# Eight-core two-layer transformer: layer 0's order of work changed, causal mask moved from TensorE to VectorE

## The chip, the cores and the metric

One Trainium2 chip, all 8 cores, one program launched once. Each core has TensorE (PE), VectorE (DVE), ScalarE (ACT), GpSimd (POOL) and SyncE (SP), which issues the DMAs. The metric is device microseconds of the slowest core. Three runs of the kernel before gave 601.37, 598.88 and 601.74 us (median 601.37).

## What is computed

Two transformer layers on 2048 tokens of width 256, in float32 inputs and outputs. Layer 0 is linear attention (elu(q)+1, elu(k)+1, 16 heads of 16), then a gated unit with 2:4 sparsity. Layer 1 is causal softmax attention and a mixture of experts. Cut to what matters here:

```python
# layer 0, attention
qp = elu(q) + 1; kp = elu(k) + 1
kv = einsum('bhsd,bhse->bhde', kp, v)
z = einsum('bhsd,bhd->bhs', qp, kp.sum(axis=2))[..., None]
attn = einsum('bhsd,bhde->bhse', qp, kv) / (z + EPS)
# layer 0, gated unit: of each 4 hidden values the 2 largest are kept
h = silu(x @ w_gate) * (x @ w_up)
y = keep_2_of_4(h) @ w_down
# layer 1, attention
logits = einsum('bhtd,bhds->bhts', q, k) * scale
weights = softmax(logits + triu(-inf, k=1))
```

## The kernel before, in words

Every product of two float32 matrices is made of three float32r products: each operand is split into a high part (ScalarE copies it, the `_hi` functions) and a low part (VectorE or GpSimd subtracts, the `_lo` functions); `PARTS` names the three pairs.

**Layer 0** (function `layer0`). All cores compute all 2048 tokens. After the projections of queries and keys the tokens go through the gated unit in four chunks of 512 (`n` = 0 to 3), each with 8 units `gate_up(n, i)` of 12 matmuls of 512 columns (line 381). For a unit, ScalarE makes the silu (607), VectorE the product (`member`, 880), ScalarE the magnitude (615). When four units are there, VectorE makes `compare` (885), `count` (896, 899) and `keep` (905), ScalarE `kept_hi` (623), VectorE `kept_lo` (913), and TensorE `down(n, s)`: 48 matmuls (401). Between the units of a chunk stand `spread(n)` (denominators to all columns, 467; VectorE divides, 918), `project(n - 1)` (414), and for the chunk before: sums and norm (VectorE `second_sums` 928 and `second_scale` 935, ScalarE `root` 574 and `second_normed` 634), `second_turn` (8 transposes, 476; `turned_hi` 639, `turned_lo` 940) and `second_queries` (489; `query_hi` 644, `query_lo` 945). In chunk 0 also the small products that make the attention's matrices: `key_token_sum` (346), `key_sum` (423), `denominators` (430), `values` (441, 445), `outer_weights` (455). After chunk 3 the keys are folded (`key_fold`, 501; `key_hi` 659, `key_lo` 950), the last `down` and the last turn follow.

The order on each engine is written out by hand, and each engine takes its list in order; semaphores tie the lists together. PSUM banks 2 to 7 are a ring of three pairs: the list `uses` gives the order in which units, spreads, turns, queries and key folds take a pair, and `bank_free` makes TensorE wait until the use three places before has been read out. SP copies the core's own rows out of each finished chunk (`own_rows`, four DMAs, line 263), and `second_normed(n)`, which overwrites those rows, waits for `own_in`.

**Attention of layer 1** (`attention_and_outputs`). 16 steps; a step makes up to 2048 columns of scores (`scores`, 1323), then 16 transposes (`turn`, 1341) and 48 matmuls with the tokens (`values`, 1353). VectorE takes the maxima (`maximum`, 1647), ScalarE the exponentials (`exp`, 1504). The causal mask is a matmul in bfloat16 of the identity by the mask (line 1327, and 1089 for the first), added to the last 128 columns of each of the 32 sections' scores. Step i + 1's scores are issued before step i's turns; the scores of a bank wait for the exponentials that read it (`ex_rdy`). The last stage is the output projections and the experts (1413 to 1445).

Of the kernel before, what the change touches and what calls it, by code (L numbers as in the profile page):

```python
# [5 lines left out]
F32 = mybir.dt.float32  # L6
# [64 lines left out]
def build(nc, d, ctab, out):  # L71

    with ExitStack() as top:
# [6 lines left out]
        def two_typed(stack, name, shape):  # L80
# [16 lines left out]
            "s_ps": sem("t_s_ps"), "c_bf": sem("t_c_bf"),  # L97
        }
        with nc.sbuf_tensor("bd", [P, P], F32, side="left") as m["bd"]:
            pass  # L100
        m["czb"], m["idb"] = [sbuf(top, n, [P, P], BF16) for n in ("czb", "idb")]
# [13 lines left out]
def layer0(nc, d, m, sem, sbuf, two_typed):  # L115
# [20 lines left out]
    uses += [("key", 0, 0), ("key", 0, 1), ("key", 1, 0), ("key", 1, 1), ("key", 2, 0), ("key", 2, 1), ("query", L, 0),  # L136
# [8 lines left out]
    with ExitStack() as st:  # L145
        def left(name, shape, dt):
# [8 lines left out]
        bd, czb, idb = m["bd"], m["czb"], m["idb"]  # L155
        causal = bo[:, 0:P]
# [33 lines left out]
        zr = bkv  # L190
# [12 lines left out]
        wk_in = [sem(f"a_wk_in{k}") for k in range(2)]  # L203
        (id_in, b_in, c_in, st_rdy, var_rdy, sqrt_rdy, rstd_rdy, nb_rdy, w_hi, w_lo, xn_rdy, bo_add, xT_ps, xh_rdy, xl_rdy, q_ps, k_ps,
# [3 lines left out]
         wk_hi, wk_lo, qk_ps, qk_hi, qk_lo, causal_in) = [sem("a_" + s) for s in (  # L208
# [4 lines left out]
             "wk_hi wk_lo qk_ps qk_hi qk_lo causal_in").split()]  # L213
# [34 lines left out]
        with nc.Block() as block:  # L248
            @block.sync
            def _(sp):  # L250
# [9 lines left out]
                def own_rows(n):  # L260
                    sp.wait_ge(o_add, n + 1)
                    for j in range(n * TC, (n + 1) * TC):
                        sp.dma_start(resid[(j % HG) * R:(j % HG + 1) * R, j // HG, :], acc[0:P:CORES, j, :]).then_inc(own_in, 16)
# [24 lines left out]
                sp.wait_ge(bo_add, NCH)  # L288
                sp.dma_start(causal, d["causal"]).then_inc(causal_in, 16)
# [14 lines left out]
                sp.wait_ge(own_in, 16 * NT)  # L304

            @block.tensor
            def _(pe):
# [110 lines left out]
                def key_sum():  # L418
                    pe.wait_ge(ksum_rdy, L)
                    pe.wait_ge(kz_rdy, 1)  # L420
# [139 lines left out]
                pe.wait_ge(m["c_bf"], 2)  # L560
# [5 lines left out]
            def _(act):  # L566
# [129 lines left out]
                silu(0, 0)  # L696
                act.wait_ge(kx_ps, NCH)
                nc.scalar.activation(kxh, ps[:, 0, :].rearrange("p (k d) -> p k d", k=KT), ACT.Copy).then_inc(kx_hi, 1)
                silu(0, 1)
                magnitude(0, 0)  # L700
                silu(0, 2)
                magnitude(0, 1)
# [3 lines left out]
                magnitude(0, 2)  # L706
                magnitude(0, 3)
                act.wait_ge(z_ps, 2)
                nc.scalar.activation(zr[:], ps[:, 1, :], ACT.Identity, bias=eps[:, 0:1]).then_inc(z_eps, 1)
                act.wait_ge(mo_ps, 1)  # L710
                nc.scalar.activation(moh.rearrange("p k o -> p (k o)"), ps[:, 0, :], ACT.Copy).then_inc(mo_hi, 1)
                silu(0, 4)
                silu(0, 5)
                kept_hi(0, 0)
                magnitude(0, 4)
# [3 lines left out]
                act.wait_ge(z_rdy, 1)  # L719
                nc.scalar.activation(zrh, zr[:], ACT.Copy).then_inc(zr_hi, 1)  # L720
# [3 lines left out]
                for n in range(1, NCH):  # L724
                    if n >= 2:
                        query_hi(n - 2)
                    silu(n, 0)
# [13 lines left out]
                    second_normed(n - 1)  # L741
# [12 lines left out]
                act.wait_ge(causal_in, 16)  # L754
                nc.scalar.activation(czb[:], causal, ACT.Copy).then_inc(m["c_bf"], 1)
                nc.scalar.activation(idb[:], ident[:], ACT.Copy).then_inc(m["c_bf"], 1)
# [20 lines left out]
            def _(pool):  # L777
# [20 lines left out]
                output_bias(0)  # L798
                output_bias(1)
# [5 lines left out]
                output_bias(2)  # L805
# [3 lines left out]
                output_bias(3)  # L809
                weights_lo(8)  # L810
                key_sums(3)
                weights_lo(9)
                pool.wait_ge(wq_hi, 1)
# [1100 lines left out]
```

## Time and profile before

| | |
|---|---|
| runs | 601.37, 598.88, 601.74 us; median 601.37 |
| profiled execution | 604.19 us, span of its slowest core (core 3) 601.2 us |
| spans of cores 0 to 7 | 594.6, 591.5, 597.6, 601.2, 590.4, 592.9, 588.8, 596.1 us |
| TensorE's mean granted clock, cores 0 to 7 | 0.985, 0.983, 0.947, 0.941, 0.988, 0.985, 0.991, 0.979 |
| busy, core 3 | PE 573.9 (95%), DVE 346.4 (58%), ACT 293.4 (49%), POOL 122.6 (20%) |
| attention's first scores in core 3 / core 6 | 282.94 / 271.43 us |

The page describes one execution on its slowest core. The span runs from the first to the last instruction; the execution's own time is 3.0 us more. Busy PE is modelled (a matmul's end overlaps the next one's start), so the distance from start to start is what a matmul costs in a row of them.

### The profile page before, as it was taken

What the parts mean: (1) busy time and instruction counts of PE and PEld (TensorE: products, weight loads), DVE (VectorE), ACT (ScalarE), POOL (GpSimd) and SP (SyncE); (2) the same over time, 40 slices, a digit from 0 to 9 for tenths busy, and PEclk for the clock granted to TensorE, in tenths of its full rate; (3) what the DMA queues carried; (4) which work ended last, traced back from release to release, by engine and by line L of the source; (5) the groups of instructions that cost most, each with busy time, mean ns of one, the idle gap of its engine ahead of it and who ended that gap; (6) DMA issues with size and microseconds to landing.
All of it is one profiled execution on the core that took longest, in us unless ns stands there. A gap on an engine that the chain in (4) does not pass through costs nothing.

```text
span 601.2 us, 9549 instructions; the slowest of 8 cores (588.8 to 601.2 us)
## 1 busy us (share of the span) xinstructions
PE 573.9 (95%) x3686; PEld 517.8 (86%) x3686; DVE 346.4 (58%) x715; ACT 293.4 (49%) x553; POOL 122.6 (20%) x68
## 2 busy tenths in 40 slices
PE   3899999999999999788999999999999999999998
PEld 2788778798898897787899999999999999999997
DVE  5963149878768877956544445545544444523653
ACT  2665424327327328546444444443445444576662
POOL 0347800000000000013902000000000000089890
PEclk9988788788888999989999999999999999999999
DMA  7322000000001001110401100000001001257950
GB/s 235 89 87 72 5 1 0 1 2 4 1 1 40 2 0 40 36 39 4 128 1 36 35 1 2 1 2 1 1 0 38 1 1 54 72 156 198 276 170 17
DMA packets 13902, 27.78 MB, mean 46 GB/s; under 512 B 2449, under 2 KB 7074, under 8 KB 13858
## 3 DMA queue, kind: packets, MB, share of 16 engines
q1 hardware_dynamic: 13858, 27.18, 15.4%
q8 instruction: 29, 0.48, 0.3%
q14 instruction: 15, 0.12, 0.1%
HBM read 26.63 MB, written 0.28 MB: 45 GB/s over the span
## 4 chain that ended last, share of the span: by engine, by line
PE 45%; POOL 4%; DMA 2%; ACT 1%; issue 0%; DVE 0%; SPq 0%; DVEq 0%; POOLq 0%
PE ps L1353 16%; PE ps L1323 16%; PE ps L1341 5%; PE ps L1435 3%; PE ps L1445 2%; POOL w0l L1640 2%; POOL acc_r L1640 2%; DMA cst<-ctab 1%; PE ps L1361 1%; DMA estg<-in_wo 1%; ACT w0h L1538 1%; PE ps L1327 0%; PE ps L1399 0%; PE ps L1373 0%; ACT xTh L1542 0%
## 5 line engine op out<-in xcount | busy, mean ns | idle before, releaser
L1647 DVE TENSOR_REDUCE mx<-ps 128x1 f32<-128x1024 f32 (+7 forms) x48 | 42.5, 910 | 104.4 <-PE ps L1323 99.9
L1353 PE MATMUL ps<-room_r,w0h 128*128 128x256 f32 x272 | 78.2, 288 | 0.0
L1353 PE MATMUL ps<-room_r,w0l 128*128 128x256 f32 x272 | 76.9, 283 | 0.0
L1353 PE MATMUL ps<-acc_r,w0h 128*128 128x256 f32 x272 | 76.9, 283 | 0.0
L1640 POOL TENSOR_TENSOR w0l<-estg,w0h 128x1024 fp32r<-128x1024 f32 (+1 forms) x14 | 29.6, 2133 | 222.4 <-ACT w0h L1538 222.4
L1511 ACT ACTIVATE w0h<-ps 128x512 fp32r<-128x512 f32 x68 | 37.3, 596 | 60.9 <-PE ps L1341 60.7
L1504 ACT ACTIVATE qp_f<-ps,nb 128x1024 f32<-128x1024 f32 (+7 forms) x48 | 41.1, 864 | 42.2 <-DVE nb L1657 34.0
L381 PE MATMUL ps<-xTh,w0h 128*128 128x512 f32 x128 | 56.5, 442 | 1.4 <-DVE hh_f L880 1.1
L401 PE MATMUL ps<-w0h,room_r 128*128 128x256 f32 x256 | 52.1, 302 | 3.4 <-DVE room_r L913 3.4
L381 PE MATMUL ps<-xTl,w0h 128*128 128x512 f32 x128 | 54.9, 429 | 0.0
L381 PE MATMUL ps<-xTh,w0l 128*128 128x512 f32 x128 | 54.8, 428 | 0.0
L1323 PE MATMUL ps<-xTh,room_r 128*128 128x512 f32 (+2 forms) x160 | 50.9, 377 | 1.8 <-PEq L248 1.8
L1353 PEld LDWEIGHTS ps<-room_r,w0h 128*128 128x128 f32 x272 | 52.2, 192 | 0.0
L1353 PEld LDWEIGHTS ps<-acc_r,w0h 128*128 128x128 f32 x272 | 52.1, 191 | 0.0
L1353 PEld LDWEIGHTS ps<-room_r,w0l 128*128 128x128 f32 x272 | 52.0, 191 | 0.0
L1677 DVE TENSOR_TENSOR w0l<-ps,w0h 128x512 fp32r<-128x512 f32 x68 | 43.8, 684 | 13.8 <-ACT w0h L1511 13.8
L401 PEld LDWEIGHTS ps<-w0h,room_r 128*128 128x128 f32 x256 | 44.7, 213 | 4.2 <-issue 4.1
L796 POOL TENSOR_TENSOR hh_r<-hh_f,hh_r 128x1024 fp32r<-128x1024 f32 x2 | 4.8, 2395 | 183.0 <-ACT hh_r L653 183.0
L401 PE MATMUL ps<-w0l,room_r 128*128 128x256 f32 x128 | 38.5, 300 | 0.0
L1341 PE MATMUL ps<-ident,qp_f 128*128 128x128 f32 x272 | 35.9, 273 | 0.8 <-DVE w0l L1677 0.6
L1341 PEld LDWEIGHTS ps<-ident,qp_f 128*128 128x128 f32 x272 | 31.2, 140 | 5.1 <-issue 2.0
L381 PEld LDWEIGHTS ps<-xTh,w0h 128*128 128x128 f32 x128 | 27.6, 216 | 8.6 <-DVE hh_f L880 1.6
(282 smaller groups left out, 1508.4 us busy)
## 6 DMA issues: line engine op xcount, KB each, us to landing
qp_f<-in_wexp SPq DMA_DIRECT2D x16, 384.0 KB, 4.4
estg<-in_wexp SPq DMA_DIRECT2D x9, 384.0 KB, 5.0
room_f<-in_w SPq DMA_DIRECT2D x6, 512.0 KB, 3.5
estg<-in_wv SPq DMA_DIRECT2D x4, 512.0 KB, 7.7
estg<-in_wo SPq DMA_DIRECT2D x4, 512.0 KB, 4.7
acc_f<-in_x SPq DMA_DIRECT2D x3, 512.0 KB, 9.4
room_f<-in_w SPq DMA_DIRECT2D x4, 256.0 KB, 6.4
ksum_f<-in_wk SPq DMA_DIRECT2D x2, 512.0 KB, 4.7
```

The costliest lines, as they stand in the source:

```text
L381: e = nc.tensor.matmul(ps[:, pair("gate", n, i) + g, :], w[a][:, o:o + P], x[b][:, k, cols(n)], start=c == 0, stop=c == 5)
L401: e = nc.tensor.matmul(ps[:, t // 2, (t % 2) * D:(t % 2 + 1) * D], hs[a][:, j, t * P:(t + 1) * P], w[b][:, o:o + D], start=s == 0 and t % ...
L1323: e = nc.tensor.matmul(flat(a, a + w), place(qk[x], j, g)[:, k, :], xT[y][:, k, tok:tok + w], start=n == 0, stop=n == 5 and not ends, skip ...
L1341: e = nc.tensor.transpose(ps[:, turned(c), k * P:(k + 1) * P], pr[i % 2][:, t * P:(t + 1) * P], ident[:])
L1353: e = nc.tensor.matmul(ps[:, 6 + u % 2, 0:D], pt[a][:, t, :], xn[b][:, t - at, :], start=t == at and k == 0, stop=t == at + j and k == 2)
L1435: e = nc.tensor.matmul(ps[:, bank(u), z * OWN:(z + 1) * OWN], ring[a][u % RING][:, c + k * P:c + (k + 1) * P], xo[b][:, k, :], start=i == ...
L1445: e = nc.tensor.matmul(ps[:, Y + t, 0:D], hp[a][:, u % HSLOTS, t * P:(t + 1) * P], ring[b][u % RING][:, W2:W2 + D], start=False, stop=u == ...
L1504: nc.scalar.activation(pr[i % 2][:, a:b], flat(a, b), ACT.Exp, bias=nb[:, i % 2, k:k + 1], scale=SCALE, accum_out=rs[:, i, x:x + 1]).then_ ...
L1511: nc.scalar.activation(pth[:, c * TC:(c + 1) * TC, :], ps[:, turned(c), :].rearrange("p (t x) -> p t x", x=P), ACT.Copy).then_inc(pt_hi, 1)
L1640: nc.gpsimd.tensor_tensor(b, staged(k), a.bitcast(F32), ALU.subtract).then_inc(w_lo, 1)
L1647: nc.vector.tensor_reduce(mx[:, i % 2, x:x + 1], flat(a, b), AX.X, ALU.max).then_inc(mx_rdy, 1)
L1677: nc.vector.tensor_tensor(ptl[:, c * TC:(c + 1) * TC, :], ps[:, turned(c), :].rearrange("p (t x) -> p t x", x=P), pth[:, c * TC:(c + 1) * ...
```

## The change

It reorders layer 0's lists on all engines and moves the causal mask.

- Chunk 0: `gate_up(0, 1)` ahead of `key_token_sum(3)`, `denominators` ahead of `values`, `spread(0)` and `gate_up(1, 0)` ahead of `down(0, 0)`; the reciprocal and the low parts of the attention's matrices ahead of `compare(0)`.
- `second_turn(n - 1)` behind `down(n, 0)` instead of ahead of it; `second_queries(n - 1)` behind the next chunk's first unit, and that of chunk 2 between `key_fold(0, 1)` and `down(L, 1)`.
- ScalarE: `second_normed(n - 1)` behind the whole chunk's silus and magnitudes; both first `key_weights_hi` behind it. VectorE: `turned_lo` between `compare` and `count`, `query_lo` behind the next `member`.
- GpSimd: `output_bias` for all chunks behind the weights' low parts; the last `key_sums` becomes a VectorE addition.
- The last chunk's own-rows DMAs get a semaphore each.
- The mask stays in float32 in SBUF (its DMA waits for `kvm_rdy`), the 32 mask matmuls and the two ScalarE copies for them go, and VectorE adds the mask in PSUM ahead of the maximum.

```diff
@@ layer0: order of the bank pairs
             uses.append(("gate", n, i))
+            if i == 0 and n >= 2:
+                uses.append(("query", n - 2, 0))
             if i == (1 if n else 7):
                 uses.append(("spread", n, 0))
         if n:
-            uses += [("turn", n - 1, 0), ("query", n - 1, 0)]
+            uses.append(("turn", n - 1, 0))
...
@@ sync
-                        sp.dma_start(resid[...], acc[0:P:CORES, j, :]).then_inc(own_in, 16)
+                        sp.dma_start(resid[...], acc[0:P:CORES, j, :]).then_inc(
+                            own_in if n < L else own_last[j % TC], 16)
...
@@ tensor
                 gate_up(0, 0)
+                gate_up(0, 1)
                 key_token_sum(3)
-                gate_up(0, 1)
                 key_sum()
                 gate_up(0, 2)
+                denominators()
                 values()
                 gate_up(0, 3)
-                denominators()
                 outer_weights()
...
+                spread(0)
+                gate_up(1, 0)
                 down(0, 0)
-                spread(0)
                 for n in range(1, NCH):
-                    gate_up(n, 0)
+                    if n >= 2:
+                        gate_up(n, 0)
+                    if n >= 2:
+                        second_queries(n - 2)
                     gate_up(n, 1)
...
+                    down(n, 0)
                     second_turn(n - 1)
-                    down(n, 0)
-                    second_queries(n - 1)
                 project(L)
                 key_fold(0, 0)
                 key_fold(0, 1)
+                second_queries(L - 1)
                 down(L, 1)
...
@@ scalar, second_normed
-                    act.wait_ge(own_in, 16 * TC * (n + 1))
+                    if n < L:
+                        act.wait_ge(own_in, 16 * TC * (n + 1))
                     for t in range(n * TC, (n + 1) * TC):
+                        if n == L:
+                            act.wait_ge(own_last[t % TC], 16)
...
@@ scalar, the chunk loop
                     if n >= 2:
+                        turned_hi(n - 2)
+                    silu(n, 0)
+                    if n >= 2:
                         query_hi(n - 2)
-                    silu(n, 0)
...
                     silu(n, 5)
-                    second_normed(n - 1)
                     magnitude(n, 4)
                     silu(n, 6)
                     magnitude(n, 5)
-                    if n == L:
-                        key_weights_hi(0)
                     silu(n, 7)
                     magnitude(n, 6)
-                    turned_hi(n - 1)
                     magnitude(n, 7)
+                    second_normed(n - 1)
+                key_weights_hi(0)
+                key_weights_hi(1)
+                turned_hi(L - 1)
+                kept_hi(L, 1)
                 query_hi(L - 1)
-                key_weights_hi(1)
-                kept_hi(L, 1)
...
@@ vector, chunk 0 and the chunk loop
+                dve.wait_ge(ksum_rdy, L - 1)
+                nc.vector.tensor_tensor(ksum[:], ksum[:], kf[L % 2], ALU.add).then_inc(ksum_rdy, 1)
...
                 member(0, 3)
+                dve.wait_ge(zr_hi, 1)
+                nc.vector.tensor_tensor(zrl, zr, zrh.bitcast(F32), ALU.subtract).then_inc(zr_lo, 1)
+                dve.wait_ge(mo_hi, 1)
+                nc.vector.tensor_tensor(mol..., ps[:, 0, :], moh..., ALU.subtract).then_inc(mo_lo, 1)
                 compare(0)
...
                     if n >= 2:
                         compare(g)
+                        turned_lo(n - 2)
                         count(g)
+                    member(n, 0)
+                    if n >= 2:
                         query_lo(n - 2)
-                    member(n, 0)
...
@@ scores
                                 e = nc.tensor.matmul(flat(a, a + w), place(qk[x], j, g)[:, k, :], xT[y][:, k, tok:tok + w],
-                                                     start=n == 0, stop=n == 5 and not ends, skip_group_check=True)
+                                                     start=n == 0, stop=n == 5, skip_group_check=True)
-                        if ends:
-                            e = nc.tensor.matmul(flat(b - P, b), idb[:], czb[:], start=False, stop=True, skip_group_check=True)
...
@@ maximum
                     dve.wait_ge(s_ps, 2 * i + a // PAIR + 1)
+                    u, j, g, at = STEP_SECS[i][k]
+                    if b == (at + j + 1) * P:
+                        nc.vector.tensor_tensor(flat(b - P, b), flat(b - P, b), causal[:], ALU.add).then_inc(masked, 1)
+                        dve.wait_ge(masked, u + 1)
                     nc.vector.tensor_reduce(mx[:, i % 2, x:x + 1], flat(a, b), AX.X, ALU.max).then_inc(mx_rdy, 1)
```

## Rows read from the trace of the kernel before

**Rows 1.** Cores: span and mean granted TensorE clock
```profile
core 3: 601.2 us, clock 0.941
```

**Rows 2.** Windows, core 3: us, busy of PE, PEld, DVE, ACT, POOL, PEclk, DMA share, GB/s
```profile
120.00:140.00 20.00, 20.00 (x113) 18.23 (x113) 16.35 (x33) 7.38 (x12) 0.00 (x0) 0.81 0.01 3
240.00:260.00 20.00, 16.73 (x116) 16.07 (x116) 17.54 (x29) 11.25 (x20) 4.08 (x2) 0.91 0.09 27
400.00:450.00 50.00, 50.00 (x351) 45.51 (x350) 26.00 (x58) 20.80 (x47) 0.00 (x0) 1.00 0.00 1
```

**Rows 3.** Windows, core 0, same columns
```profile
120.00:140.00 20.00, 20.00 (x124) 17.98 (x123) 17.24 (x33) 8.51 (x14) 0.00 (x0) 1.00 0.01 3
```

**Rows 4.** Waits of PE, core 3: total us, times, longest
```profile
PE ps L476 <- ACT acc_f L634: 2.3, 5, 1.4
```

**Rows 5.** Waits of PE, core 6: total us, times, longest
```profile
PE ps L346 <- DVE room_f L868: 4.8, 2, 2.4
PE ps L401 <- DVE room_r L913: 4.5, 2, 3.0
PE ps L476 <- ACT acc_f L634: 3.7, 11, 1.4
PE ps L381 <- DVE hh_f L880: 1.8, 1, 1.8
```

**Rows 6.** Timeline of PE, core 3, one step's scores: start us, us, instruction
```profile
322.06 0.28 PE L1323 MATMUL ps<-xTh,w0l 128*128 128x256 f32 x1
322.18 0.23 PE L1327 MATMUL ps<-czb,idb 128*128 128x128 bf16 x1
322.22 0.42 PE L1323 MATMUL ps<-xTh,w0h 128*128 128x384 f32 x1
322.48 0.34 PE L1323 MATMUL ps<-xTl,w0h 128*128 128x384 f32 x1
322.65 0.34 PE L1323 MATMUL ps<-xTh,w0l 128*128 128x384 f32 x1
```

**Rows 7.** One line's instructions, core 3: ns min/median/max, first and last start
```profile
L1006 DVE TENSOR_TENSOR room_f<-ps,bd x2: 281/286/292, 79.3 to 79.5; 128x128 f32<-128x128 f32 x2
```

**Rows 8.** Timelines of ACT and PE, core 3: last exponential, next step's first scores
```profile
353.46 1.11 ACT L1504 ACTIVATE qp_f<-ps,nb 128x1024 f32<-128x1024 f32 x1
...
356.98 0.40 PE L1323 MATMUL ps<-xTh,w0h 128*128 128x512 f32 x1
```

**Rows 9.** Timelines of DVE, ACT and PE, core 3, end of chunk 3
```profile
237.21 0.69 DVE L880 TENSOR_TENSOR room_f<-sg_f,ps 128x512 f32<-128x512 f32 x1 [1.41 <-ACT sg_f L607]
239.73 0.69 DVE L880 TENSOR_TENSOR room_f<-sg_f,ps 128x512 f32<-128x512 f32 x1 [1.83 <-ACT sg_f L607]
240.73 1.29 DVE L940 TENSOR_TENSOR xTl<-ps,xTh 128x512 fp32r<-128x512 f32 x2 [0.32 <-ACT xTh L639]
...
238.15 1.06 ACT L653 ACTIVATE hh_r<-hh_f 128x1024 fp32r<-128x1024 f32 x1 [0.45 <-DMA hh_f<-in_wk]
...
254.51 0.36 PE L401 MATMUL ps<-w0h,room_r 128*128 128x256 f32 x1 [3.27 <-DVE room_r L913]
```

**Rows 10.** Last norm, core 3: timelines of DVE and ACT, and the own-rows DMAs
```profile
265.79 0.16 DVE L935 SCALAR_TENSOR_TENSOR nb<-mv,rstd 128x4 f32<-128x4 f32 x1
...
266.95 2.07 ACT L634 ACTIVATE acc_f<-acc_f,nb,rstd 128x256 f32<-128x256 f32 x4 [1.40 <-DMA resid<-acc_f]
...
L263 SPq DMA_DIRECT2D resid<-acc_f x16: 492/574/590, 137.8 to 265.0; - x16
```

**Rows 11.** Timelines of DVE and PE, core 3, chunk 0 into chunk 1
```profile
83.98 3.50 DVE L885 TENSOR_TENSOR room_f<-room_f 128x1536 bf16<-128x1536 f32 x3 [0.76 <-ACT room_f L615]
98.26 0.69 DVE L880 TENSOR_TENSOR room_f<-sg_f,ps 128x512 f32<-128x512 f32 x1
...
98.50 0.39 PE L401 MATMUL ps<-w0h,room_r 128*128 128x256 f32 x1 [0.17 <-DVE room_r L913]
115.34 0.79 PE L381 MATMUL ps<-xTh,w0h 128*128 128x512 f32 x1 [1.13 <-DVE hh_f L880]
```

More of the change, by code:

```diff
@@ L96, in build @@
             "ps": top.enter_context(nc.psum_tensor("ps", [P, 8, CH], F32)),
-            "s_ps": sem("t_s_ps"), "c_bf": sem("t_c_bf"),
+            "s_ps": sem("t_s_ps"), "causal_in": sem("t_causal_in"),
         }
-        with nc.sbuf_tensor("bd", [P, P], F32, side="left") as m["bd"]:
-            pass
-        m["czb"], m["idb"] = [sbuf(top, n, [P, P], BF16) for n in ("czb", "idb")]
+        m["causal"] = sbuf(top, "bd", [P, P], F32)
         for name, shape in (("qp", [P, KT, T]), ("acc", [P, NT, D]), ("room", [P, ROOM])):
@@ L134, in layer0 @@
         if n:
-            uses += [("turn", n - 1, 0), ("query", n - 1, 0)]
-    uses += [("key", 0, 0), ("key", 0, 1), ("key", 1, 0), ("key", 1, 1), ("key", 2, 0), ("key", 2, 1), ("query", L, 0),
+            uses.append(("turn", n - 1, 0))
+    uses += [("key", 0, 0), ("key", 0, 1), ("query", L - 1, 0), ("key", 1, 0), ("key", 1, 1), ("key", 2, 0), ("key", 2, 1), ("query", L, 0),
              ("key", L, 0), ("key", L, 1)]
@@ L203, in layer0 @@
         wk_in = [sem(f"a_wk_in{k}") for k in range(2)]
+        own_last = [sem(f"a_own_last{k}") for k in range(TC)]
         (id_in, b_in, c_in, st_rdy, var_rdy, sqrt_rdy, rstd_rdy, nb_rdy, w_hi, w_lo, xn_rdy, bo_add, xT_ps, xh_rdy, xl_rdy, q_ps, k_ps,
@@ L207, in layer0 @@
          zr_hi, zr_lo, zb_ps, at_rdy, at_hi, at_lo, p_ps, own_in, n2_rdy, t2_ps, t2_hi, t2_lo, wq_in, wq_hi, wq_lo, q2_ps, q2_hi, q2_lo,
-         wk_hi, wk_lo, qk_ps, qk_hi, qk_lo, causal_in) = [sem("a_" + s) for s in (
+         wk_hi, wk_lo, qk_ps, qk_hi, qk_lo) = [sem("a_" + s) for s in (
              "id_in b_in c_in st_rdy var_rdy sqrt_rdy rstd_rdy nb_rdy w_hi w_lo xn_rdy bo_add xT_ps xh_rdy xl_rdy q_ps k_ps "
@@ L212, in layer0 @@
              "zr_hi zr_lo zb_ps at_rdy at_hi at_lo p_ps own_in n2_rdy t2_ps t2_hi t2_lo wq_in wq_hi wq_lo q2_ps q2_hi q2_lo "
-             "wk_hi wk_lo qk_ps qk_hi qk_lo causal_in").split()]
+             "wk_hi wk_lo qk_ps qk_hi qk_lo").split()]
         def cols(n):
@@ L303, in _ @@
                 wk_load(3)
-                sp.wait_ge(own_in, 16 * NT)
+                sp.wait_ge(own_in, 16 * TC * L)
+                for k in range(TC):
+                    sp.wait_ge(own_last[k], 16)
             @block.tensor
@@ L696, in _ @@
                 silu(0, 0)
+                silu(0, 1)
                 act.wait_ge(kx_ps, NCH)
                 nc.scalar.activation(kxh, ps[:, 0, :].rearrange("p (k d) -> p k d", k=KT), ACT.Copy).then_inc(kx_hi, 1)
-                silu(0, 1)
                 magnitude(0, 0)
+                magnitude(0, 1)
                 silu(0, 2)
-                magnitude(0, 1)
+                act.wait_ge(z_ps, 2)
+                nc.scalar.activation(zr, ps[:, 1, :], ACT.Identity, bias=eps[:, 0:1]).then_inc(z_eps, 1)
+                magnitude(0, 2)
                 act.wait_ge(kvm_rdy, KT)
@@ L705, in _ @@
                 silu(0, 3)
-                magnitude(0, 2)
                 magnitude(0, 3)
-                act.wait_ge(z_ps, 2)
-                nc.scalar.activation(zr[:], ps[:, 1, :], ACT.Identity, bias=eps[:, 0:1]).then_inc(z_eps, 1)
                 act.wait_ge(mo_ps, 1)
                 nc.scalar.activation(moh.rearrange("p k o -> p (k o)"), ps[:, 0, :], ACT.Copy).then_inc(mo_hi, 1)
+                act.wait_ge(z_rdy, 1)
+                nc.scalar.activation(zrh, zr, ACT.Copy).then_inc(zr_hi, 1)
                 silu(0, 4)
                 silu(0, 5)
+                magnitude(0, 4)
                 kept_hi(0, 0)
-                magnitude(0, 4)
                 silu(0, 6)
@@ L808, in _ @@
                 weights_lo(7)
-                output_bias(3)
                 weights_lo(8)
-                key_sums(3)
                 weights_lo(9)
+                for n in range(NCH):
+                    output_bias(n)
                 pool.wait_ge(wq_hi, 1)
@@ L990, in _ @@
                 key_features(L)
+                dve.wait_ge(kf_rdy, NCH)
+                dve.wait_ge(ksum_rdy, L - 1)
+                nc.vector.tensor_tensor(ksum[:], ksum[:], kf[L % 2], ALU.add).then_inc(ksum_rdy, 1)
                 member(0, 0)
+                member(0, 1)
                 dve.wait_ge(kx_hi, 1)
@@ L995, in _ @@
                 nc.vector.memset(kz, 0.0).then_inc(kz_rdy, 1)
-                member(0, 1)
                 dve.wait_ge(c_in, 64)
@@ L1002, in _ @@
                 member(0, 2)
+                dve.wait_ge(z_eps, 1)
+                nc.vector.reciprocal(zr, zr).then_inc(z_rdy, 1)
                 dve.wait_ge(kvT_ps, 1)
@@ L1014, in _ @@
                 member(0, 5)
[L1015 to L1017 removed]
                 kept_lo(0)
                 member(0, 6)
[L1020 to L1021 removed]
                 member(0, 7)
[L1023 to L1024 removed]
+                divide(0)
                 compare(1)
                 count(1)
[L1027 removed]
                 divided_lo(0)
@@ L1052, in _ @@
                     member(n, 7)
-                    turned_lo(n - 1)
                 g = 2 * NCH - 1
@@ L1056, in _ @@
                 count(g)
-                query_lo(L - 1)
+                turned_lo(L - 1)
                 keep(g)
@@ L1064, in _ @@
                     key_lo(h)
+                query_lo(L - 1)
                 second_sums(L)
@@ L1086, in first_scores @@
                 e = nc.tensor.matmul(m["ps"][:, c, :], qk[0][:, k, j, :], x[:, k, c * CH:(c + 1) * CH], start=n == 0,
-                                     stop=n == KT * len(PARTS) - 1 and c == 0, skip_group_check=True)
+                                     stop=n == KT * len(PARTS) - 1)
                 n += 1
-    e = nc.tensor.matmul(m["ps"][:, 1, CH - P:CH], m["idb"][:], m["czb"][:], start=False, stop=True, skip_group_check=True)
     e.then_inc(m["s_ps"], 1)
@@ L1144, in attention_and_outputs @@
     with ExitStack() as st:
-        czb, idb, s_ps, c_bf = [m[k] for k in ("czb", "idb", "s_ps", "c_bf")]
+        causal, s_ps, causal_in = [m[k] for k in ("causal", "s_ps", "causal_in")]
         mx = sbuf(st, "mx", [P, 2, 3], F32)
@@ L1318, in scores @@
                         tok, w = a - at * P, max(b - a, 2 * P)
-                        ends = b == (at + j + 1) * P
                         n = 0
```

33 lines of the change are left out of this document (9 added, 24 removed).

## The prediction, made before the changed kernel was run

> **What bounds the kernel now.** I read the cores first, then the windows by stage, then TensorE's waits, then the timelines around each edit. The slowest core is core 3 with a span of 601.2 us [rows 1]. In the attention its TensorE is busy 50.00 of 50.00 us at the full clock (2.4 GHz) [rows 2]: whatever is taken off its queue there comes off the time. In layer 0 it is nearly as full, but two things cost it. One is waits, mostly for VectorE. The other is the clock: from about 40 to 190 us cores 2 and 3 show a granted clock of 0.81, between the two levels, where core 0 shows 1.00 and gets 124 matmuls into the 20 us instead of 113 [rows 2, 3]. At the slower clock VectorE and ScalarE keep ahead of TensorE, so the waits that core 6 shows over the whole layer (3.7 us in 11 waits at the turns, 4.5 at `down`, 4.8 at the key sums) are in core 3 only partly there (2.3 us in 5 waits at the turns) [rows 4, 5]. So the slowest core has less to gain from better order than the others. Its late part, from 193 us, is at the full clock except where it has just waited: 0.91 in 240 to 260 us [rows 2].
>
> **The mask.** 32 bfloat16 matmuls go from TensorE. Each is shown as 230 ns, but that overlaps its neighbours. From the last product ahead of a mask to the second one behind it is 322.06 to 322.48 = 0.42 us; without the mask it would be one step of a 256-column product, 322.06 to 322.18 = 0.12, and one of a 384-column one, 322.48 to 322.65 = 0.17, so 0.29 [rows 6]. A mask costs 0.13 us, 32 of them 4.2 us. TensorE waits for nobody there, so all of it counts: **-4.2 us**. A rule speaks for less: the Trainium skill (TensorE: Matmul & The Clock Gate, Back-to-back issue gap) gives about 81 ns for a 128-column matmul in a stream of weight loads and matmuls; by that the term would be an estimated 2.6 us. The row is 0.13 us, since the step behind the mask is lengthened too; I go by the row.
>
> In its place VectorE adds 128x128 floats in PSUM. The nearest row is a 128x128 float32 product of PSUM and SBUF: 286 ns [rows 7]. At most two sections end in the second half of a step's scores, so the maxima come 0.6 to 0.7 us later there, with the semaphore. What waits for them are the exponentials, and for those the next step's first scores: the last exponential ends at 353.46 + 1.11 = 354.57, the first scores that need the bank start at 356.98 [rows 8]. 2.4 us of slack cover 0.7. Price 0; with the cover gone it would be at most 32 x 0.3 = 10 us.
>
> **End of chunk 3.** Now VectorE waits 1.41 and 1.83 us for the silus of units 6 and 7 (the second sits behind the norm of the chunk before and behind the key weights, 0.45 of wait and 1.06), and then 0.32 and 1.29 for `turned_lo` ahead of `compare` [rows 9]. With `second_normed`, `key_weights_hi` and `turned_hi` behind the magnitudes these 4.85 us fall away from the front of `compare(7)`; member 7 and its magnitude still take 0.6 us more than that leaves, so it starts about 4.2 us earlier. Behind `count` stands `turned_lo` (1.3) where `query_lo` (about as long, 1.4) stood, so `kept_lo(7)` ends 4.1 us earlier and `down(3, 1)` can start at about 250.4 instead of 254.51 [rows 9]. TensorE has the same work ahead of it in another order, less the turn's waits, and the 3.27 us that it now waits there: it is through at about 250.3. **-4.1 us.** The order moves `key_weights_hi(0)` behind the norm: copied at about 240.8, split by GpSimd by 243.6, needed by `key_fold(0, 0)` at about 244.3, so 0.7 us of cover; if that goes, the fold is late by the rest. The turn, behind `down(3, 0)`, comes at about 240.4, the norm is done at 239.8.
>
> **Last norm.** nb is there at 265.79 + 0.16 = 265.95, but ScalarE starts at 266.95, when all four own-rows DMAs have landed; they are issued 574 ns apart [rows 10], so the first lands some 1.7 us ahead of the last. With a semaphore each the norm starts with nb: **-1.0 us**, and TensorE's 1.39 us of waiting ahead of the last turn shrinks to 0.4.
>
> **Chunks 1 and 2.** In a core at full clock each chunk holds about 1.1 us of waits of TensorE at the turn and ahead of unit 7 [rows 5]; behind `down` the turn finds its rows normed. In core 3 these two chunks lie in the slow stretch and have no such wait. 0.27 us at most in chunk 3: **-0.3 us**. `second_queries` behind the next unit takes its pair of banks from the turn before it, which is read out some 4 us earlier; VectorE stands idle for about 1.6 us between `compare` and `turned_lo`, but its list is about 36.5 of 43 us long and catches up. The same holds for ScalarE, now held by `turned_hi` ahead of silu(n, 0).
>
> **Chunk 0.** The two products' low parts now stand ahead of `compare(0)`, and these wait for `outer_weights`, ScalarE's two copies and two subtractions. I put the start of `compare(0)` in core 3 at 88.0 instead of 83.98. From there to the end of `member(0, 6)` it is 98.26 + 0.69 - 83.98 = 15.0 us now, of which about 2.1 (a wait of 1.5, the moved subtraction of 0.6) go: 12.9, so 100.9 [rows 11]. `gate_up(1, 0)` needs that bank pair, and TensorE is there, behind `spread(0)`, at about 99.4: a **new wait of 1.5 us** in place of those of 1.13 and 0.17 [rows 11]. Added up (1.5, a unit 3.3, `down` 6.6, a unit 3.3, spread 1.3) `gate_up(1, 2)` starts at about 115.6 to 115.9 where it started at 115.34: **+0.4 us**. In core 6, where the key sums waited 2.4, `down` 1.5 and the unit 1.8 [rows 5], the same sum gives -3.3 us. `key_token_sum(3)` finds its features when it comes a unit later. The reciprocal goes to where VectorE waits for `values`. The VectorE addition for the key sums (1.2 us) lies ahead of the first silu, where VectorE waits. GpSimd's list is bare from 75 us on; the weights' last low part comes earlier, `wq_lo` some 6 us later and is needed a chunk and a half on. SP's mask DMA is issued at about 80 us, ahead of own rows needed at 130.
>
> **Clock.** 0.91 over 20 us is 3.6 us at the lower level (1.2 GHz), 1.8 us lost, right behind the wait of 3.27 us [rows 2, 9]. Without that wait the loss goes or stays; I take half: **-0.9 us** (between 0 and -1.8).
>
> Sum for core 3: -4.2 - 4.1 - 1.0 - 0.3 + 0.4 - 0.9 = **-10.1 us**. The profiled execution is 604.19 us (its span 601.2 and 3.0 around it), so it would become 594.1; it lies 2.8 us above the median of the runs, and against 601.37 the same sum gives **591.3 us**. Outputs and experts follow the attention at the same distance: TensorE has one wait of 0.5 us there.
>
> **Rivals.**
> A. The slowest core gains what an undisturbed one does. Then chunk 0 gives -3.3, chunks 1 and 2 give -1.1 each, and no clock is lost to begin with: -4.2 - 4.1 - 1.0 - 3.3 - 2.2 = -14.8, 586.6 us. For it: the 0.81 stretch is in two cores of eight and need not be in every run. Against: the slowest core of this execution has it.
> B. The new order brings nothing: the new wait ahead of `gate_up(1, 0)` grows to some 4 us, and a late `key_weights_lo` moves the wait from `down` to `key_fold`. Only the mask is left, 597.2 us. For it: covers of 0.6 to 0.7 us.
> C. VectorE's additions eat the mask's gain too (a step's slack of 2.4 us goes at 1.1 us an addition): about 600 us, no change. Rows of 0.29 us speak against it.
> D. Slower: a denser TensorE keeps the 0.81 clock for longer. It would show in the attention, where the clock is now 1.00. By the matmuls of the two windows, 124 to 113, each 10 us of such a stretch cost 1 us. It decides from about 100 us of stretch beyond 190 us, which eats the 10.1; with 150 us it is 606 us. Against: in 300 to 500 us TensorE is as dense as can be, and the core that had the slow stretch is at 1.00 there [rows 2]. The Trainium skill (TensorE: Matmul & The Clock Gate, The HAM clock gate) says that dense matmuls on three cores of a die take the whole die to 13/16 of the clock. The 0.81 is that ratio, but in this trace it holds neither for the whole die (core 0) nor in the dense attention [rows 2, 3].
> E. That the change doesn't do what it says is small here: the mask matmuls are gone from the text.
>
> **How the numbers follow.** 0.5% (3 us) is about what a measurement of this kernel tells from no change. Forecast 0.55 (588 to 595 us), A 0.16, B 0.14 (595 to 598.3), C 0.09, D 0.06. Faster is forecast, A and B: 0.85; same is C; slower is D. The range, 584.5 to 597.5, takes in A with its lower neighbours and B; C and D are left out.
>
> **What would show it.** Right: no line 1327 rows, a first `scores` about 6 us earlier in core 3 and 10 in core 6; attention of each core shorter by 4.2; 32 additions of about 0.29 us in VectorE; `down(3, 1)` without a wait over 1 us; the last turn's wait at 0.4; a new wait of 1 to 2 us at line 381 near 100 us, for the product of unit 6. Wrong: a wait of TensorE for exponentials in the attention, a turn waiting for the norm, a fold waiting for GpSimd, a clock below 1.00 behind 300 us.

## The result, and the profile after

The runs of the changed kernel are at 575.28, 576.05, 576.38 and 607.04 us, their median at 576.21 (the last has the stretch told of below in three pairs of cores); the ratio to before is 0.956, 95% interval 0.949 to 0.962 (a second set of runs: 0.955, 0.951 to 0.959). The forecast was 591.3, its range 584.5 to 597.5. Faster was right; the gain is more than twice the forecast, and the range misses it.

One thing must be known to read the numbers: in some executions of nearly all of these kernels two neighbouring cores (0 and 1, 2 and 3, ...) run at 0.81 of the clock, mostly for some 150 us, and below those executions are left out and "mean span" is over cores without that stretch. It was in 37 of 124 pairs in 31 executions of the kernel before; the execution on whose core 3 the prediction rests has such a pair [rows 1, 2].

| | executions without it, us | mean | mean span |
|---|---|---|---|
| before | 7: 598.30 to 601.66 | 600.0 | 593.8 |
| after | 9: 575.28 to 577.36 | 576.6 | 573.3 |

The time fell by 23.4 us and the mean span by 20.5: the slowest core lay 3.5 us above the mean of the eight before and lies 1.5 above it now, and the time around the span is 1.8 instead of 2.6 us.

The views of after, in the order of the rows of before. Cores, beside [rows 1]: all eight within 2 us.

```profile
core 0: 573.4 us, clock 0.994
core 3: 573.5 us, clock 0.994
core 6: 572.8 us, clock 0.991
```

Waits of TensorE, core 6, beside [rows 5] (total us, times, longest):

```profile
PE ps L384 <- DVE room_f L883: 2.6, 4, 1.8
PE ps L404 <- DVE room_r L916: 1.8, 1, 1.8
PE ps L469 <- DVE room_f L883: 1.7, 1, 1.7
PE ps L491 <- DVE xTl L943: 1.5, 2, 0.9
PE ps L349 <- DVE room_f L871: 1.3, 1, 1.3
PE ps L478 <- ACT acc_f L642: 0.8, 3, 0.4
```

The turns' 3.7 us are 0.8 now, `down`'s 4.5 are 1.8, the key sums' 4.8 are 1.3; new are `spread(0)` (line 469), the unit behind it (in line 384) and the last two `second_queries` (line 491; 0.65 and 0.90).

Windows of core 0 before, then after (us; busy of PE, PEld, DVE, ACT, POOL; granted clock; DMA share; GB/s):

```profile
20.00:40.00 20.00, 14.59 (x66) 11.86 (x65) 16.41 (x30) 11.61 (x15) 8.33 (x4) 0.83 0.20 66
60.00:80.00 20.00, 15.93 (x71) 13.39 (x71) 4.20 (x8) 9.19 (x14) 12.32 (x6) 0.83 0.01 4
100.00:120.00 20.00, 17.14 (x89) 14.03 (x89) 16.43 (x22) 6.65 (x11) 0.00 (x0) 0.91 0.00 1
```

```profile
20.00:40.00 20.00, 18.18 (x110) 15.68 (x109) 15.90 (x35) 16.25 (x21) 6.96 (x3) 1.00 0.26 85
60.00:80.00 20.00, 19.76 (x119) 15.66 (x118) 13.02 (x17) 7.81 (x15) 14.06 (x7) 1.00 0.02 5
80.00:100.00 20.00, 16.66 (x89) 13.99 (x88) 18.72 (x35) 7.29 (x12) 0.00 (x0) 0.91 0.00 1
100.00:120.00 20.00, 20.00 (x122) 17.46 (x121) 14.51 (x24) 7.20 (x12) 0.00 (x0) 1.00 0.01 1
```

In core 0 three windows below the full level (2.4 GHz) have become one: the granted clock fell towards the lower level (1.2 GHz) behind waits, and most of those waits are gone. 110 matmuls fit into the first window where 66 did.

Where the time came from, by TensorE's marks, in two cores that had no 0.81 stretch before (us, after less before):

| stage | core 0 | core 6 | forecast for such a core |
|---|---|---|---|
| start to first `gate_up` (56.99, 55.60 before) | -5.9 | -4.6 | 0 |
| to `gate_up(1, 2)` | -7.0 | -3.0 | -3.3 |
| to `gate_up(3, 4)` | -4.7 | -3.4 | -2.2 |
| to the first scores | -3.1 | -3.2 | -5.1 |
| from there to the end | -0.4 | -1.9 | -4.2 |
| span | -21.2 | -16.0 | -14.8 |

The mask: no line 1327, and in its place 32 additions. The scores' timeline, core 3, beside [rows 6], and the line of the additions, beside [rows 7] (ns min/median/max):

```profile
320.17 0.28 PE L1330 MATMUL ps<-xTh,w0l 128*128 128x256 f32 x1
320.29 0.34 PE L1330 MATMUL ps<-xTh,w0h 128*128 128x384 f32 x1
320.46 0.34 PE L1330 MATMUL ps<-xTl,w0h 128*128 128x384 f32 x1
```

```profile
L1654 DVE TENSOR_TENSOR ps<-ps,bd x32: 285/298/300, 257.5 to 477.1; 128x128 f32<-128x128 f32 x32
```

From 320.17 to 320.46 is 0.29 us, 0.13 less than with the mask's matmul, as worked out. From the first `values` to the last it is 217.7 instead of 221.0 us in core 6; that stretch holds 28 of the 32, so a mask there gave 0.12 us.

End of chunk 3, core 3, beside [rows 9]: VectorE, GpSimd and TensorE.

```profile
215.40 1.28 DVE L883 TENSOR_TENSOR room_f<-sg_f,ps 128x512 f32<-128x512 f32 x2
217.44 3.50 DVE L888 TENSOR_TENSOR room_f<-room_f 128x1536 bf16<-128x1536 f32 x3 [0.76 <-ACT room_f L620]
220.97 3.52 DVE L899 TENSOR_TENSOR room_f<-room_f 128x512 bf16<-128x512 bf16 x4
224.41 1.42 DVE L902 TENSOR_TENSOR room_f<-room_f 128x512 bf16<-128x512 bf16 x4
```

```profile
220.40 2.79 POOL L802 TENSOR_TENSOR hh_r<-hh_f,hh_r 128x1024 fp32r<-128x1024 f32 x1 [145.05 <-ACT hh_r L661]
```

```profile
231.99 0.35 PE L404 MATMUL ps<-w0h,room_r 128*128 128x256 f32 x1 [1.81 <-DVE room_r L916]
242.71 0.73 PE L478 MATMUL ps<-ident,acc_f 128*128 128x128 f32 x2 [0.43 <-ACT acc_f L642]
```

The waits for silus are gone, but the first `count` takes 3.52 us where the same instructions take 1.42 right behind it: GpSimd's `key_weights_lo(0)` runs beside it. So 1.81 us of the wait at `down(3, 1)` stay. The last turn's wait is 0.43, as forecast.

### The profile page after: what moved, and what is told of

Read it like the earlier page. It is cut to its first block, busy times and chain, and to the rows that moved or that the text cites. A ratio compares the mean times of both kernels' runs of the same rounds, so it can differ in the third digit from the quotient of the medians.

```text
span 573.5 us, 9516 instructions; the slowest of 8 cores (571.8 to 573.5 us)
## 1 busy us (share of the span) xinstructions
PE 546.8 (95%) x3654; PEld 497.5 (87%) x3654; DVE 355.9 (62%) x748; ACT 291.7 (51%) x551; POOL 122.2 (21%) x67
## 4 chain that ended last, share of the span: by engine, by line
PE 45%; POOL 4%; DMA 4%; DVE 1%; ACT 1%; issue 0%; SPq 0%; DVEq 0%; POOLq 0%
PE ps L1358 17%; PE ps L1330 16%; PE ps L1346 5%; DMA cst<-ctab 3%; PE ps L1440 3%; POOL w0l L1645 2%; PE ps L1450 2%; POOL acc_r L1645 2%; PE ps L1366 1%; DMA estg<-in_wo 1%; PE ps L1404 1%; DVE mx L1656 0%; ACT w0h L1543 0%; DVE w0l L1686 0%; PE ps L1378 0%
## 5 line engine op out<-in xcount | busy, mean ns | idle before, releaser
L1358 PE MATMUL ps<-room_r,w0h 128*128 128x256 f32 x272 | 76.9, 283 | 0.0
L384 PE MATMUL ps<-xTh,w0h 128*128 128x512 f32 x128 | 52.1, 407 | 2.5 <-DVE room_f L883 2.5
L384 PE MATMUL ps<-xTh,w0l 128*128 128x512 f32 x128 | 50.4, 394 | 0.0
L384 PE MATMUL ps<-xTl,w0h 128*128 128x512 f32 x128 | 50.4, 394 | 0.0
L404 PE MATMUL ps<-w0h,room_r 128*128 128x256 f32 x256 | 47.4, 283 | 1.8 <-DVE room_r L916 1.8
L404 PEld LDWEIGHTS ps<-w0h,room_r 128*128 128x128 f32 x256 | 40.4, 191 | 2.5 <-issue 2.2
L404 PE MATMUL ps<-w0l,room_r 128*128 128x256 f32 x128 | 36.2, 283 | 0.0
L1330 PEld LDWEIGHTS ps<-xTh,room_r 128*128 128x128 f32 x160 | 29.9, 193 | 6.2 <-issue 2.0
```

The source lines that it names most:

```text
L384: e = nc.tensor.matmul(ps[:, pair("gate", n, i) + g, :], w[a][:, o:o + P], x[b][:, k, cols(n)], start=c == 0, stop=c == 5)
L404: e = nc.tensor.matmul(ps[:, t // 2, (t % 2) * D:(t % 2 + 1) * D], hs[a][:, j, t * P:(t + 1) * P], w[b][:, o:o + D], start=s == 0 and t % ...
L1330: e = nc.tensor.matmul(flat(a, a + w), place(qk[x], j, g)[:, k, :], xT[y][:, k, tok:tok + w], start=n == 0, stop=n == 5, skip_group_check= ...
L1358: e = nc.tensor.matmul(ps[:, 6 + u % 2, 0:D], pt[a][:, t, :], xn[b][:, t - at, :], start=t == at and k == 0, stop=t == at + j and k == 2)
```

## Experiments

**1. The four parts of the change, each alone in the kernel before** (together they are the change; on one chip, where before gave 599.5 in five executions, mean span 593.6; on two other chips its mean span was 594.7 and 593.4, so a difference of about 1 us between runs on two chips says nothing).

GpSimd's additions of the output bias put behind the low parts of the weights:

```diff
@@ gpsimd
-                output_bias(0)
-                output_bias(1)
...
-                output_bias(2)
...
-                output_bias(3)
...
+                for n in range(NCH):
+                    output_bias(n)
```

> The kernel before with one edit: GpSimd's four output-bias additions stand behind the weights' low parts. Theory P (GpSimd's additions at 20 to 25 us hold up VectorE's norm, and the waits of TensorE there let its clock fall; the slow 0.81 stretch of cores 2 and 3 comes after that): 8 to 14 us faster than before, about 590 us, first score matmul of a core at full clock 4 to 6 us earlier, no core with a stretch at 0.81. Rival Q (the slow stretch is chance or comes from the later waits in chunk 0): 3 to 5 us faster, and cores with a mean clock below 0.96 are still there.

Measured: 591.36 to 592.87, ratio 0.988 (0.985 to 0.991); mean span 587.5, -6.1 us. The prediction had priced this at nothing. It lies between the two sizes expected here, and the stretch is rarer but not gone: one execution of four has it, against 8 of 13 of the kernel before on this chip.

The mask alone (the last two hunks of the change, with its DMA and without the copies):

```diff
@@ scores
-                        if ends:
-                            e = nc.tensor.matmul(flat(b - P, b), idb[:], czb[:], start=False, stop=True, skip_group_check=True)
@@ maximum
+                    if b == (at + j + 1) * P:
+                        nc.vector.tensor_tensor(flat(b - P, b), flat(b - P, b), causal[:], ALU.add).then_inc(masked, 1)
```

> The kernel before with the mask part alone: no mask matmul, VectorE adds the mask in PSUM. By the prediction's term (0.13 us a mask, all of it on TensorE's queue): 4.2 us faster, about 597.4 us, steps of the attention shorter by 0.13 or 0.26 us. Rival: the additions delay the first turns, and only some 2 us are left, 599.5 us. The slow 0.81 stretch in cores 2 and 3 stays by both.

Measured: 595.79 to 597.68, ratio 0.995 (0.989 to 1.001), mean span 590.8, -2.8 us. The interval reaches no change, but the traces are plain: from the first `values` to the last all eight cores are 3.3 us shorter. The size is between the two expected.

Turn, queries, norm and the last own rows alone (chunks 1 to 3):

```diff
@@ tensor
-                    second_turn(n - 1)
                     down(n, 0)
-                    second_queries(n - 1)
+                    second_turn(n - 1)
@@ scalar
-                    second_normed(n - 1)
...
+                    second_normed(n - 1)
```

> The kernel before with the turns' part alone: turn behind the next down, queries behind the next unit, norms behind the chunk's units, the tail's order, a semaphore for each of the last own-rows DMAs. By the prediction: 5 us from the end of chunk 3 to the last turn, 1 us a chunk in cores at full clock; 594 to 596 us. Since the last down still waited 1.8 us in the changed kernel, I now expect 3 us for the tail and 1.5 us a chunk. Rival, that the order of the turns also rids the cores of the slow stretch: below 590 us.

Measured: 594.01 and 595.26, ratio 0.992 (0.989 to 0.995), mean span 587.6, -6.0 us, as expected just above. The wait at `down(3, 1)` (line 407 here) is 1.8 in this kernel too:

```profile
245.43 0.36 PE L407 MATMUL ps<-w0h,room_r 128*128 128x256 f32 x1 [1.83 <-DVE room_r L925]
```

Chunk 0 alone:

```diff
@@ tensor
                 gate_up(0, 0)
+                gate_up(0, 1)
                 key_token_sum(3)
-                gate_up(0, 1)
...
-                down(0, 0)
                 spread(0)
+                gate_up(1, 0)
+                down(0, 0)
```

> The kernel before with chunk 0's part alone: second unit ahead of the last key sum, denominators ahead of the values, spread and a unit ahead of the first down, last key addition on VectorE. By the prediction +0.4 us in a core with the slow stretch and -3.3 us in one at full clock: 598 to 602 us. Rival: if the wait of 2.4 us at 60 us and those of 1.5 and 1.8 us at 95 to 112 us are what let the clock fall or set off the slow stretch, 592 us or less and no core below 0.96.

Measured: one execution, 590.01, without an interval; mean span 586.6, -7.0 us. The other four (602.89 to 603.13) have the stretch, so the rival was right on the time and wrong that the stretch would go. TensorE's two new waits in core 6, and core 0's windows:

```profile
92.25 0.46 PE L466 MATMUL ps<-w0h,hdb 32*128 32x512 f32 x1 [1.88 <-DVE room_f L880]
95.16 0.64 PE L381 MATMUL ps<-xTh,w0h 128*128 128x512 f32 x1 [1.75 <-DVE room_f L880]
```

```profile
60.00:80.00 20.00, 20.00 (x121) 16.06 (x120) 11.02 (x14) 11.28 (x19) 11.05 (x5) 1.00 0.02 5
80.00:100.00 20.00, 16.36 (x64) 12.70 (x64) 17.33 (x27) 9.64 (x17) 0.00 (x0) 0.91 0.00 0
100.00:120.00 20.00, 20.00 (x129) 17.76 (x128) 14.46 (x26) 6.54 (x13) 0.00 (x0) 1.00 0.00 1
```

From the first `gate_up` to `gate_up(1, 2)` it is 52.6 us in core 6 and 52.7 in core 0. Before it was 56.5 and 59.6: core 6 lost least there, with a clock of 0.91 at 60 to 80 and 1.00 at 100 to 120 us, core 0 most, with 0.83 and 0.91. So -3.3 was right for core 6 (-3.9) and half of what core 0 gains.

The four sum to -21.9 us of mean span; all together gave -20.5. They interact by 1.4 us at most.

**2. The bias put back into the changed kernel** (the first edit undone).

> The changed kernel with one part undone: the output-bias additions of GpSimd back in their old places. If they cost what they gave in the kernel before (6 to 7 us in cores without a slow stretch), about 582.5 us. Rival, that the other edits had already made room for VectorE at the start: at most 2 us, 577 to 578 us.

Measured: 581.44 in the one execution without the stretch, mean span 577.9: +4.6 us against the changed kernel on other chips. The same sign and most of the size, from the other side; about 582.5 us had been expected.

**3. Why a GpSimd step costs TensorE time.** VectorE and GpSimd of the kernel before, core 6, then VectorE in the changed one:

```profile
21.66 1.33 DVE L836 TENSOR_SCALAR rstd<-mv 128x4 f32<-128x4 f32 x1
...
24.30 2.12 DVE L845 TENSOR_SCALAR room_f<-acc_f,mv,rstd 128x256 f32<-128x256 f32 x4
```

```profile
20.57 4.72 POOL L792 TENSOR_TENSOR acc_f<-acc_f,bo 128x1024 f32<-128x1024 f32 x2 [20.13 <-DMA resid<-in_heads]
```

```profile
21.12 0.17 DVE L839 TENSOR_SCALAR rstd<-mv 128x4 f32<-128x4 f32 x1
...
22.60 1.38 DVE L848 TENSOR_SCALAR room_f<-acc_f,mv,rstd 128x256 f32<-128x256 f32 x4
```

Beside GpSimd's additions four values a lane take VectorE 1.33 us, not 0.17, and a norm 2.12, not 1.38. To tell this from the additions' other effects, two additions of the same shape into an unused buffer stand at the old place, in the kernel of the first edit (they are extra work; the result uses nothing of them):

```diff
@@ gpsimd, kernel with the bias late
+                for k in range(2):
+                    nc.gpsimd.tensor_tensor(hh0[...], bo[...], bo[...], ALU.add).then_inc(dum, 1)
```

> The kernel before with the output bias late, as in the run with that edit, plus two GpSimd additions of the same size at the old place, on a buffer that nobody uses yet. Theory (GpSimd's activity at 20 to 25 us holds up VectorE, whatever it works on): VectorE's norms at 24 and 28 us take 2.1 and 2.4 us again in place of 1.4, and the gain of 6 to 7 us is gone, 597 to 600 us. Rival (it was the place of the weights' low parts or the token tiles being written): the gain stays, about 592.5 us.

Measured: 594.13 and 594.74, mean span 589.5: +2.0 us against the first edit, which ran on another chip; by the kernel before on each of the two chips it is +0.9. The 597 to 600 us expected, with the whole gain gone, did not come. Core 4: GpSimd, VectorE, and TensorE's wait for what stands behind the norm in VectorE's list:

```profile
21.95 3.79 POOL L802 TENSOR_TENSOR hh_f<-bo 128x1024 f32<-128x1024 f32 x2 [21.50 <-DMA resid<-in_heads]
```

```profile
22.58 3.96 DVE L848 TENSOR_SCALAR room_f<-acc_f,mv,rstd 128x256 f32<-128x256 f32 x4
```

```profile
PE ps L316 <- DVE qp_f L867: 2.5, 1, 2.5
```

The contention is shown, and that TensorE waits for it; that it makes up the whole 6.1 us is not. The first `key_token_sum` starts at 31.7 us before, at 28.3 with the first edit and at 30.2 with the two additions (means of eight cores): they give back 1.9 of 3.4 us. In core 4 they meet one norm; the real ones in core 6 meet the small instruction and two norms (1.33, 2.12, and 2.43 us at 27.86). What the two also leave out is the third and fourth addition. In cores 0, 5 and 7 of before TensorE waits for GpSimd's key sums, whose list these two stand in; core 0:

```profile
PE ps L423 <- POOL ksum_f L787: 1.6, 1, 1.6
```

Five cores (cores 0, 5, 7 at 1.6 to 1.7, 2 and 3 at 0.5) have more than 0.2 us there; with the first edit, and with the two extra additions, none has that row. So the step has two ways to TensorE: VectorE slowed beside it, and GpSimd's own queue. How the remaining 4 to 5 us divide between that wait, the other norms and the clock behind them was not separated.

**4. The end of chunk 3.** If the slow `count` is GpSimd's doing, `key_weights_lo(0)` on VectorE must bring it back:

```diff
@@ gpsimd, changed kernel
-                key_weights_lo(0)
@@ vector, behind the last count
+                dve.wait_ge(wk_hi, 1)
+                nc.vector.tensor_tensor(wkl[0], wkr[0], wkh[0].bitcast(F32), ALU.subtract).then_inc(wk_lo, 1)
```

> The changed kernel with the first key weights' low part made by VectorE (1.2 us) behind count(7) in place of GpSimd. Theory (GpSimd's 2.8 us there stretch count(7) from 1.4 to 3.5 us, which is why the last down gained only 2.0 of the 4.1 us predicted): count's first half back at 1.4 us, last down 0.9 us earlier, 575 us. Rival (the stretch has another cause): count stays at 3.5 and the down comes 1.2 us later.

Measured: 575.21 to 576.22, ratio 0.953 (0.946 to 0.959), mean span 572.7, -0.6 us, which is within what chips differ by. VectorE, core 6:

```profile
220.95 1.43 DVE L898 TENSOR_TENSOR room_f<-room_f 128x512 bf16<-128x512 bf16 x4
```

`count` is back at 1.43, so the slowing was GpSimd's doing; `down(3, 1)` waits 0.2 instead of 1.8, and the 0.65 at `second_queries(2)` is gone. Most of it goes again: the first `key_fold` now waits 1.4 us for its low part, and the last turn 0.7 instead of 0.4.

**5. The two new waits of chunk 0.** VectorE makes the members 5 and 6 behind `keep(0)` and `kept_lo(0)`; here each goes ahead of one of them, and ScalarE's silu(0, 6) ahead of `kept_hi(0, 0)`:

```diff
@@ vector, changed kernel
-                keep(0)
                 member(0, 5)
-                kept_lo(0)
+                keep(0)
                 member(0, 6)
+                kept_lo(0)
@@ scalar
-                kept_hi(0, 0)
                 silu(0, 6)
+                kept_hi(0, 0)
```

> The changed kernel with VectorE's member(0, 5) ahead of keep(0) and member(0, 6) ahead of kept_lo(0), ScalarE's silu(0, 6) ahead of kept_hi(0, 0). Theory (the two new waits of 1.7 and 1.8 us at 87 and 90 us, for those two products, also let the clock fall to the lower level for 5 us): waits of 0 and 1.1, the clock at 1.00 in 80 to 100 us, first down 4 to 5 us earlier, 572 us. Rival (VectorE is the bound by then and only passes the wait on): gain under 1.5 us.

Measured: 571.50 to 573.08 in four executions, ratio 0.947 (0.940 to 0.953), mean span 569.0, -4.3 us. Core 6, TensorE and its window:

```profile
87.20 0.49 PE L384 MATMUL ps<-xTh,w0h 128*128 128x512 f32 x1 [1.04 <-DVE room_f L883]
```

```profile
80.00:100.00 20.00, 18.96 (x104) 15.57 (x103) 19.96 (x37) 7.24 (x13) 0.00 (x0) 1.00 0.00 1
```

In the changed kernel these are waits of 1.68 and 1.76 us, and a clock of 0.83 in the same window. `gate_up(1, 2)` starts at 99.78 instead of 104.50: 4.7 us, of which 2.4 are waits; the rest is the clock that no longer falls behind them. The mean over eight cores, -4.3 us, says nearly the same. This is the cleanest measure of the case: **a wait cost about twice its length.**

**6. Both edits of 4 and 5, with the changed kernel itself beside them on the same chip.**

> The changed kernel with both later edits: the two members and a silu of chunk 0 taken forward, and key_weights_lo(0) on VectorE. If the two gains stand in different places (chunk 0, and the last down) they add: 572.2 us less 0.7 to 0.9, 571.3 to 571.6 us, and count(7) takes 1.4 us. Rival, that the second edit only hands its wait on to the first key fold and the last turn: no difference to the first edit alone, 572.2 us, with TensorE waiting about 1.4 us at key_fold(0, 0) and 0.7 at the last turn.

> The changed kernel itself once more, on the same chip and in the same rounds as the one with both later edits: 575.3 to 576.4 us where no pair of cores falls into the 0.81 stretch. If the two edits gain what their own runs showed, it stands 4 to 5 us behind that kernel; if their gain was the chip's, less than 2 us.

Measured: 571.11 to 572.96 in five executions, mean 572.0, ratio 0.946 (0.942 to 0.950), against 576.34 to 577.36, mean 576.9, ratio 0.955, for the changed kernel: -4.9 us, so the gain is the edits'. Against the first edit alone (572.3, on another chip) nothing that can be told is added, as the rival had it. Core 6, TensorE at the first `key_fold`:

```profile
220.28 0.36 PE L503 MATMUL ps<-qp_r,hh_r 128*128 128x256 f32 x1 [1.34 <-issue]
```

The kernel of experiment 5 beats both kernels; the second edit is not worth its lines.

## Why the prediction was wrong, point by point

- **Step that failed first: the base.** "Sum for core 3" took core 3's path as the slowest core's. It was the 0.81 stretch of one execution, which about three in ten pairs of cores show. Its 0.4 us for chunk 0 and 0.3 for the turns belong to a core in which TensorE is slowed and the others keep ahead. The first scores of core 3 came 25.4 us earlier (282.94 to 257.59), not the 6 that it named. This is rival A's mechanism, which was given 0.16; three runs at nearly the same time and the word "slowest" carried too much. The spans of cores 0, 1, 4, 5 and 7 stood in the table.
- **Rival A's sum failed too** (586.6 against 576.2). It took the fastest core, core 6, for the undisturbed one. Core 0 gains 21.2 us, core 6 16.0. So the base explains 4.7 of the 15 us between forecast and result; of the terms, against rival A's, the bias is worth 6.1 more, chunk 0 3.7 more, the turns and the mask 1.3 and 1.4 less, and the slowest core's nearness to the mean is most of the rest.
- **"GpSimd's list is bare from 75 us on"** looked only at where the additions go, not at where they come from. The step was priced at nothing and gave -6.1 us: beside the additions VectorE was slower and TensorE waited (experiment 3).
- **Clock: -0.9 us** was one window at the end of layer 0. By the windows of core 0 it falls at 20 to 40, 60 to 80 and 100 to 120 us as well, behind waits that the change removes. The fall at the end of layer 0 did not go: in core 6 the clock was 0.93 at 240 to 260 us and 0.99 at 260 to 280 before and is 0.96 and 0.95 now, and in core 0 it was 1.00 in both and is 0.94 and 0.98. Chunk 0 gives -7.0 of mean span instead of -3.3, and core 0 shows why: both cores have the same waits in the new order, and core 0 had more falls to lose.
- **Chunk 0's new wait** came where it was forecast, for unit 6's product, at 1.76 us instead of 1.5. It is the second of two: `spread(0)` waits 1.68 for member 5, which the text had not. In spite of both, core 6 gains 3 us there, since the old waits at the key sums, at `down` and at the unit went; experiment 5 shows what the new ones cost.
- **End of chunk 3: -4.1 us** was mis-sized. The three delays ahead of `compare(7)` fell away; the cover that was named ("0.7 us of cover" for the fold) held, but the step that uses it, GpSimd's subtraction, now runs beside `count` and slows it by 2.1 us (3.52 against 1.42). The last own rows' semaphores gave the 1.0 (wait 1.39 to 0.43). Two waits that the text had not, 0.65 and 0.90 us in core 6, stand at the last two `second_queries`, for VectorE's `turned_lo`; before, core 0 had the second of them, core 6 neither. From `gate_up(3, 4)` to the first scores -3.2 came of -5.1 and 0.3 for unit 7.
- **Chunks 1 and 2**: -1.1 each was forecast for a core at full clock; the period of a chunk went from 43.4 to 41.7 us in core 6, -1.7.
- **Mask: -4.2 us** gave -2.8 alone. TensorE's queue is shorter nearly as worked out, and no exponential is late, so rival C didn't come: from first to last `values` 3.3 us go. Between the first scores and the first `values` some come back: 0.3 by the mask's own doing (11.28 us before, 11.57 in core 7 with the clock at 1.00), and in core 6 another 1.1 (12.67), where the clock is 0.95 in the window at 260 us. Behind the last `values` the outputs and experts, 79.5 us before in seven of eight cores, take 79.3 to 81.0 now, and 79.6 to 80.9 with the mask's part alone; the prediction had them at the same distance, and what lengthens them was not looked into. The 2.6 us that the prediction worked out from the Trainium skill's 81 ns (TensorE: Matmul & The Clock Gate, Back-to-back issue gap) are near the net, but by another way: the step shown got shorter by 0.13 us, as the row said, and other places gave some back.
- **Rivals B and D**: TensorE waits for nobody new in the units of chunks 1 to 3, `key_fold(0, 0)` waits for nobody, and the granted clock of cores 0 and 6 is 1.00 from 300 to 500 us. The denser TensorE drew no slower clock.

With the terms as measured alone (-6.1, -7.0, -6.0, -2.8) from 600 the sum is 578; 576.6 was measured, with the cores nearer together.

## What to carry to other kernels

Read several cores, and for an eight-core kernel several executions, before one core is called the bound: take the common path, not the slowest's accident. The waits of 1.7 us in dense work cost about their length again through the clock here, so price removed waits at up to twice, and new ones too. For every step that is moved between engines or along GpSimd's list, look at what VectorE runs beside it, both at the old place and the new.

## What was not expected of the hardware

**VectorE beside GpSimd.** A 0.17 us instruction took 1.33 us, four bfloat16 sums 3.52 instead of 1.42, and a norm of float32 rows 3.96 instead of 1.38, each beside a GpSimd addition or subtraction. The Trainium skill (SBUF — State Buffer, SBUF: two separate sides) says that the two share one pair of ports under an exclusive lock, which VectorE needs for some instructions, such as one with two SBUF inputs beside a GpSimd one that reads SBUF: who comes second waits for the whole instruction. By that, `count` in core 3 would be held from 220.97 to the end of the subtraction at 220.40 + 2.79 = 223.19 and take 1.42 + 2.22 = 3.64 us; the trace has 3.52 and agrees. `compare`, already running when the subtraction came, took 3.50 as ever, and GpSimd's 2.79 instead of its usual 2.4 fits with a little waiting of its own behind `compare`.

**The 0.81 stretch.** It takes neighbouring cores in pairs, in the kernel before and in the changed one. In the four kept traces that have it (before, and experiments with the mask alone, the turns alone and the bias put back) it begins at 35 to 37 us and is over at about 200, and all eight cores run the attention at 1.00. It can be longer: in one execution of before (654.01 us) and one of the kernel with the two extra additions (648.38) the four cores of a die show 0.81 to 0.84 as the mean of their whole span.

It does not come equally often:

| kernels | executions with the stretch |
|---|---|
| before; mask, turns, chunk 0 alone; bias put back; two extra additions: GpSimd adds at about 20 us | 24 of 31; 6 of 10, 4 of 6, 4 of 5; 3 of 4; 4 of 6 |
| bias late alone; changed; experiments 4, 5, 6: no such addition | 1 of 4; 2 of 11; 1 of 5, 0 of 4, 1 of 6 |

That is 45 of 62 against 5 of 30, and 13 of 17 against 1 of 9 on the one chip of experiments 2, 4 and 5 and the two extra additions. The changed kernel and the one with the bias put back differ in nothing but those additions (2 of 11, 3 of 4, on different chips). So moving the additions seems to bring a second gain that the 6.1 us do not hold: fewer executions with the stretch. By what way they favour it, and what starts it, stays open.
